# Merging the four stores per column block of the q and k passes into one store each

### What does this kernel compute?

```python
def pattention(x, K, V):
    scale = EMB ** (-0.5)
    a = jax.nn.softmax(scale * jnp.einsum('btc,nc->btn', x, K), axis=-1)
    return jnp.einsum('btn,nc->btc', a, V)
...
h = layer_norm(x)
k = pattention(h, kK, kV)
q = pattention(h, qK, qV)
v = pattention(h, vK, vV)
...
o = causal_sdpa(to_heads(q), to_heads(k), to_heads(v))
o = pattention(o, pK, pV)
x = o + x_in
x = pattention(layer_norm(x), fK, fV)
return x + x_inter
```

### What was edited?

The four stores of a column block, one for each tile of 128 tokens, become one store whose access pattern has a further dimension of length 4. In a q pass SyncE issues 1 DMA for each cc instead of 4; in a k pass GpSimd issues 2 instead of 8. The bytes, the places they go to and the run of 128 elements that is contiguous in HBM (256 B in cc_out, 512 B in q_sp) stay the same, and so do the waits.

```diff
                         if kind == "q":
                             cx.wait(sy, "dv")
-                            for tau in range(TPG):
-                                dma(sy, q_sp[128 * (t0 + tau):128 * (t0 + tau + 1),
-                                             128 * cc:128 * (cc + 1)],
-                                    ev32[:, 128 * tau:128 * (tau + 1)], sem="sd")
+                            qdst = bass.AP(q_sp.tensor, (128 * t0) * D + 128 * cc,
+                                           [[D, 128], [128 * D, TPG], [1, 128]])
+                            qsrc = bass.AP(ev32, 0, [[512, 128], [128, TPG], [1, 128]])
+                            dma(sy, qdst, qsrc, sem="sd")
...
                             cx.wait(gp, "gp")
-                            for tau in range(TPG):
-                                rb0 = 512 * half + 128 * tau
-                                dma(gp, cc_out[G][rb0:rb0 + 128,
-                                                  128 * cc:128 * (cc + 1)],
-                                    stg_h[:, 128 * tau:128 * (tau + 1)], sem="gd")
-                                dma(gp, cc_out[G][rb0:rb0 + 128,
-                                                  1024 + 128 * cc:1024 + 128 * (cc + 1)],
-                                    stg_l[:, 128 * tau:128 * (tau + 1)], sem="gd")
+                            kof = (512 * half) * CCW + 128 * cc
+                            kdims = [[CCW, 128], [128 * CCW, TPG], [1, 128]]
+                            ksrc = [[2048, 128], [128, TPG], [1, 128]]
+                            dma(gp, bass.AP(cc_out[G].tensor, kof, kdims),
+                                bass.AP(stg_h, 0, ksrc), sem="gd")
+                            dma(gp, bass.AP(cc_out[G].tensor, kof + 1024, kdims),
+                                bass.AP(stg_l, 0, ksrc), sem="gd")
```

### What does the profiler show before the change?

One profiled execution on the slowest core, in us unless ns is written; L12 is line 12 of the kernel. 1 busy time (PEld: TensorE's weight loads), 2 busy tenths in 40 slices (PEclk: granted clock), 3 DMA queues, 4 the chain that ended last, 5 costly groups with the idle time before them and its releaser, 6 DMA issues.

```text
span 10123.4 us, 122753 instructions; the slowest of 8 cores (10064.1 to 10123.4 us)
## 1 busy us (share of the span) xinstructions
PE 6199.3 (61%) x47560; PEld 3465.5 (34%) x47560; DVE 2208.3 (22%) x3882; ACT 1438.6 (14%) x2362; POOL 2127.7 (21%) x1811
## 2 busy tenths in 40 slices
PE   0000006876777787787656666666569779688598
PEld 0000002333333333333355556665524334233243
DVE  0000002122121211212254444444311211211111
ACT  0000002022021211202012222222210110101101
POOL 3333330211202102020333344444400000000000
PEclk9999998977878888797878888888879889799797
DMA  3344442212222221221244445544522222222221
GB/s 88 116 117 130 139 114 96 95 60 86 89 78 92 71 96 59 84 100 67 82 117 123 131 133 148 149 138 138 148 75 99 71 83 84 79 77 84 78 91 42
DMA packets 516673, 998.96 MB, mean 99 GB/s; under 512 B 86851, under 2 KB 103363, under 8 KB 514052
## 3 DMA queue, kind: packets, MB, share of 16 engines
q1 hardware_dynamic: 260868, 521.82, 16.0%
q10 hardware_dynamic: 170496, 311.57, 9.6%
q0 software_dynamic: 84736, 157.72, 6.0%
HBM read 887.79 MB, written 147.13 MB: 102 GB/s over the span
## 4 chain that ended last, share of the span: by engine, by line
PE 45%; DMA 22%; DVE 11%; issue 7%; POOL 6%; ACT 5%; SPq 1%; ACTq 1%; DVEq 0%; POOLq 0%
PE psA L172 14%; PE psA L174 13%; PE psA L173 13%; DMA wb_l<-cc_out 8%; POOL stg_l L273 3%; DVE o_facc L662 2%; DMA stg_h<-fv 1%; SPq L154 1%; POOL cc_out L154 1%; DMA stg_h<-fkT 1%; DMA h3T_h<-o_sp 1%; ACTq L154 1%; PE psA L653 1%; PE psB L217 1%; DMA cc_out<-stg_l 1%
## 5 line engine op out<-in xcount | busy, mean ns | idle before, releaser
L217 PE MATMUL psB<-identt,ht 128*128 128x128 f32 x448 | 94.1, 374 | 1885.2 <-DVE ht L198 1828.0
L172 PE MATMUL psA<-wa_h,wb_h 64*128 64x128 bf16 x4352 | 461.7, 239 | 505.0 <-DMA wb_l<-cc_out 438.2
L217 PEld LDWEIGHTS psB<-identt,ht 128*128 128x128 f32 x448 | 73.0, 194 | 1911.1 <-issue 1911.1
L621 PE MATMUL psB<-PT_h,wb_h 128*65 128x128 bf16 x2176 | 430.2, 235 | 262.5 <-DVE PT_l L764 193.6
L463 POOL TENSOR_TENSOR PT_l<-Pf,PT_h 128x512 bf16<-128x512 f32 x80 | 92.3, 1153 | 2084.9 <-DVE PT_h L460 2084.9
L768 POOL TENSOR_TENSOR PT_l<-stg,PT_h 128x1024 bf16<-128x1024 f32 x136 | 413.9, 3044 | 469.0 <-DVE PT_h L761 468.8
L768 POOL TENSOR_TENSOR PT_l<-o_facc,PT_h 128x1024 bf16<-128x1024 f32 x136 | 415.1, 3052 | 442.4 <-DVE PT_h L761 442.4
L172 PEld LDWEIGHTS psA<-wa_h,wb_h 64*128 64x128 bf16 x4352 | 291.5, 105 | 546.6 <-issue 546.1
L172 PE MATMUL psA<-h3T_h,wb_h 128*128 128x512 bf16 x896 | 350.0, 391 | 190.5 <-DMA wb_l<-pkT_l 75.1
L174 PE MATMUL psA<-wa_h,wb_l 64*128 64x128 bf16 x4352 | 466.2, 240 | 0.0
L173 PE MATMUL psA<-wa_l,wb_h 64*128 64x128 bf16 x4352 | 465.2, 240 | 0.0
(11 more groups left out here) (295 smaller groups left out, 15455.8 us busy)
## 6 DMA issues: line engine op xcount, KB each, us to landing
wb_l<-cc_out ACTq DMA_DIRECT2D x272, 260.0 KB, 3.6
wb_h<-cc_out SPq DMA_DIRECT2D x272, 260.0 KB
wb_l<-cc_out ACTq DMA_DIRECT2D x272, 256.0 KB, 3.0
wb_h<-cc_out SPq DMA_DIRECT2D x272, 256.0 KB
stg<-fkT SPq DMA_DIRECT2D x16, 1024.0 KB
stg<-fv SPq DMA_DIRECT2D x32, 512.0 KB
wb_h<-fkT_h SPq DMA_DIRECT2D x64, 256.0 KB
wb_l<-fkT_l SPq DMA_DIRECT2D x64, 256.0 KB
```

The costliest lines, as they stand in the source:

```text
L172: te.matmul(pap, lh, rh, start=start, stop=False, tile_position=tp)
L621: te.matmul(ob, wb_h[:, vb + 65 * h:vb + 65 * (h + 1)], PT_h[:, pc:pc + 128], start=(i == 0 and h % 4 == 0), stop=False)
```

### What were the times without the change?

| what | value |
|---|---|
| time, median of 3 runs | 10457.79 us |
| the profiled execution's own time | 10124.98 us |
| span of the profiled execution | 10123.4 us |
| PE busy | 6199.3 us (61%) |
| POOL (GpSimd) busy | 2127.7 us (21%) |
| first k pass's stores, 1751 to 1815 us: PE busy, POOL busy, granted clock | 40.51 us, 37.95 us, 0.87 |
| first q pass's stores, 1979 to 2015 us: PE busy, granted clock | 36.00 us, 1.00 |
| GpSimd's issue of h3T_h<-o_sp, median | 877 ns |
| cc_out<-stg_l of 260 KB (the v pass), issue to landing | 3.0 us |

### What was predicted before the run?

The k passes were taken as bound by the evacuation-to-store-landing turn, not TensorE. With 95 us from 56 turns and 15 us from q passes, the sum was 110 us less, about 1.1%: 10345 us, range 10220 to 10460 us.

### What happened to the run time?

Faster: a run takes 1.4% less time than it did.

The changed kernel took 10258.05 us, the median of 10 runs, against 10481.71 us for the kernel before, also 10. The ratio, taken from executions in which no die was disturbed, is 0.9856, with a 95% interval of 0.9832 to 0.988: about 1.4% faster. The profiled execution after took 9969.95 us, against 10124.98 before.

The account below looks back on a forecast made before the run.

Parts of the forecast that it names:

- the turn through VectorE, ScalarE, GpSimd and the stores, and not TensorE, sets the pace in the k passes: k passes: evacuations wait for the previous block's store; a turn takes about 9.1 us, matmuls need about 5.2, PE idles.
- The saving in issues: k-pass turn on GpSimd: six issues fewer; 4.3 us of issuing becomes about 1.4 us for two merged issues, 2.9 less.
- The landing: End of a k-pass turn: a merged 128 KB store lands in 3.0 us instead of 1.8, 1.2 us more.
- The forecast of 1.7 us less for a turn: k passes: issue saving against later landing leaves about 1.7 us less a turn, times 56: 95 us.
- The way to the slower side: k passes: if a merged store lands in 5.5 us, a turn grows 0.8 us and time rises 45 us to about 10500.
- The q term: q passes: evacuations wait 33.0 us in all for stores; 15 us counted as saved.
- The clock: TensorE: denser work may lower its clock, 0.87 in k passes against 1.00 in the first q pass, giving back some gain.

### Why was the prediction right in its direction and short in its sum?

The forecast was 110 us or 1.1% less, and the ratio of 0.9856 says 1.4%, about 146 us, with an interval of 121 to 170. The two medians differ by 224 us, part of it by chance, so that 10258.05 us lies within the forecast range of 10220 to 10460 us says less than the ratio does.

The main cause of the gain is the turn of the k passes' loop, the time from one evacuation to the next. Each evacuation of a 128 x 512 block waits until the stores of the block before have landed, because there is one buffer; with six issues fewer on GpSimd the turn fell from 8.98 to 6.75 us, and 56 turns on each core make 124 of the 130 us by which the k loops (the stretches from the first to the last evacuation of each k pass, 8 on a core) became shorter. Two runs beside the kernel before, which took 10096.0 to 10131.4 us there, show it from both sides: with all the small stores kept but two buffers in turn the kernel took 9911.8 us, and with the merged stores kept but the turn lengthened to 9.33 us by repeated work on GpSimd it took 10159.5 us. With the k passes' stores alone merged the ratio to before was 0.9892 (0.9861 to 0.9924) and the k loops were as short as with the whole change.

- That the turn through VectorE, ScalarE, GpSimd and the stores, and not TensorE, sets the pace in the k passes held: of the 56 evacuations that follow another in their pass, 56 waited last for a store before and 54 after, on the profiled core.
- The saving in issues was forecast at 2.9 us a turn and measured 2.97, from the first issue's start to the last one's start, where the landing begins to count (3.73 us before, 0.76 after). The merged issues cost 0.77 and 0.75 us each, inside the 0.55 to 0.9 forecast. The forecast counted up to the last issue's end; counted so, the saving is 2.8 us, and the difference is small.
- The landing was the term mis-sized: 1.2 us more was forecast, from 1.8 to 3.0, and it is 2.5, so 0.7 us more. The forecast of 1.7 us less for a turn became 2.22, and its 95 us became 124. The way to the slower side, a landing of 5.5 us, did not come near. Here the Trainium skill states, in "DMA: Bandwidth & Descriptors", section "Anatomy of one DMA — SWDGE (gpsimd) path", that a GpSimd DMA has a fixed cost of about 2.0 us and that its moving part is the bytes over 436 GB/s; an estimate by it would add 0.2 us for the 96 KB more. The trace has 0.7 us, so the direction agrees, but the store of 256-byte pieces grew by more, and the measurement decides.
- The q term missed its mechanism, and that its size was not far off is luck. The forecast counted 15 us saved out of the 33.0 us that evacuations in the q passes waited for q_sp's stores. But their loops of 36.3 us from first to last evacuation stayed at 36.3, since seven blocks of matmuls at full clock last as long: the waits were hidden. About 9 us (838.1 to 829.2 summed over the four gaps from a q loop to the next k loop) appeared behind the loops, where the next loads of x follow the last q stores in SyncE's queue. With the q stores alone merged the stage from the first k evacuation to the last was 10.8 us shorter than before (3109.2 against 3120.0 us, means of the cores); its two comparable times, 10132.2 and 10215.1 us, are too few to show so little.
- The clock went the other way. The forecast was that TensorE, working denser, might lose clock; in the first k loop it rose from 0.87 to 0.96. The forecast's own two figures pointed there, 0.87 where TensorE idled and 1.00, 2.4 GHz throughout, where it did not. In the k loops the higher clock gained little by itself, as TensorE is not what they wait for: with the turn lengthened by work on GpSimd, the k loops took 530.2 to 532.0 us on all cores, while the matmuls of a q loop took 36.3 us on some and 44.1 at a lower clock on others. The Trainium skill, "TensorE: Matmul & The Clock Gate", section "Part 1: The HAM clock gate", says that the throttled clock is the default and that activity releases it, and the trace agrees: 0.86 again in the first k loop when the turn was lengthened, and 1.00 in the first q pass before and in the first k loop with two buffers.
- Pauses of GpSimd between issues were not in the sum. Before, four turns on every core took 11.7 us or more instead of 8.98; after, five or six took 0.9 to 1.8 us longer than 6.75. This adds some 6 us to the gain. What GpSimd does in these pauses is not shown.

Together: 130 us from the k loops, about 9 behind the q loops, and about 6 between a k loop's end and the next q loop (673.8 to 667.4 us summed over the four, 667.6 with the k stores alone merged); the gaps from one k loop straight to the next grew by about 4 (944.3 to 948.0 us over three), which leaves 141. What moved these last two is not shown. The ratio of 0.9856 stands for about 146 us of some 10110. The spans of the two profiled executions differ by more, but part of that lies in stages that the change does not touch, ahead of the first k evacuation (6.5 us) and behind the last (12 us, means of the cores), and is not explained by it.

### What carries over to other kernels?

Where a store stands inside a loop that a single buffer closes, count the turn in full: every issue up to the last, and the landing of the last. Merging stores takes issues out and gives back part of it in the landing. A second buffer takes the evacuation, the high part and the landing out of the turn and leaves GpSimd's own work for a block, its eight issues included (5.98 us), and it brought more here (about 200 us against 146) without merging anything. The two were not run together. Shortening a wait that the profile books on a store is worth nothing while the matmuls of the loop last longer.

### What did the runs show of the hardware that was not expected?

- A GpSimd DMA of four pieces a row costs 0.77 us to issue, one of a single piece 0.54: three more pieces a row for 0.23 us. Its landing goes from 1.8 us (32 KB) to 2.5 (128 KB, the same 256-byte pieces).
- The granted clock of TensorE followed the turn of a loop that TensorE does not bound: in the first k loop, with the same matmuls, it was 0.87 with a turn of 8.98 us, 0.96 with 6.75, 0.86 with 9.33 and 1.00 with two buffers.
- GpSimd paused 2.86 us between two DMA issues with nothing to wait for that the profile shows. Its four long turns before were the same four on every core, and after the change it had five others, again the same on every core (one core had a sixth); with a third of the issues to cc_out (192 for 576, the v passes' included) the pauses came to 8.8 us in all on the profiled core instead of 16.4. What GpSimd does in them is not shown.
